# Causal mask of the row maxima moved from TensorE to VectorE, and the first mixture's combining merged into the second projection, in a two-layer transformer on one core

**Profiler page.** One profiled execution on the slowest core, in us unless ns is written; L12 is line 12 of the kernel. 1 busy time (PEld: TensorE's weight loads), 2 busy tenths in 40 slices (PEclk: granted clock), 3 DMA queues, 4 the chain that ended last, 5 costly groups with the idle time before them and its releaser, 6 DMA issues. The chain is left out here.

```text
span 3018.5 us, 48416 instructions
## 1 busy us (share of the span) xinstructions
PE 2481.3 (82%) x17035; PEld 1573.4 (52%) x17035; DVE 1602.2 (53%) x3042; ACT 1280.2 (42%) x2743; POOL 639.3 (21%) x1060
## 2 busy tenths in 40 slices
PE   4674999999876099999974869999999999993385
PEld 2341344444326099999972515555555555553353
DVE  4586767676625211111106577676776776723733
ACT  0241555555552033333322516565665665660032
POOL 7351333333332511111110000000000000001443
PEclk6685999999985599999996959999999999995577
DMA  4245433433202423323413761232233224005455
GB/s 114 80 144 133 72 65 66 71 66 65 52 13 50 132 86 102 118 94 103 131 43 125 244 104 33 40 62 44 39 51 53 39 38 68 16 12 125 104 149 193
DMA packets 215991, 252.11 MB, mean 84 GB/s; under 512 B 38332, under 2 KB 166284, under 8 KB 215621
## 3 DMA queue, kind: packets, MB, share of 16 engines
q1 hardware_dynamic: 172102, 168.60, 25.6%
q0 software_dynamic: 19776, 44.22, 4.8%
q10 hardware_dynamic: 23872, 36.19, 3.8%
HBM read 276.06 MB, written 87.74 MB: 121 GB/s over the span
## 5 line engine op out<-in xcount | busy, mean ns | idle before, releaser
L1019 ACT ACTIVATE attn_prob<-attn_ps_scores_and_out 128x512 f32<-128x512 f32 (+3 forms) x1792 | 880.4, 554 | 697.7 <-PE attn_ps_scores_and_out L932 374.3
L737 DVE CUSTOM_DVE_ANT_0 attn_junk<-attn_ps_aux,all_bias_strip 128x1024 bf16<-128x1024 f32 x512 | 617.1, 1223 | 217.8 <-PE attn_ps_aux L715 212.8
L715 PE MATMUL attn_ps_aux<-attn_k_rows,attn_q_rows 96*128 96x512 bf16 (+3 forms) x1792 | 529.3, 377 | 91.9 <-DMA attn_k_rows<-qk_parts 70.2
L932 PE MATMUL attn_ps_scores_and_out<-attn_q_rows,attn_k_rows 122*128 122x512 bf16 (+4 forms) x1792 | 563.1, 361 | 16.5 <-ACT attn_prob L1019 13.1
L731 DVE TENSOR_REDUCE attn_mx<-attn_ps_aux 128x1 f32<-128x640 f32 (+6 forms) x352 | 351.2, 1024 | 125.9 <-PE attn_ps_aux L718 124.4
L939 PE MATMUL attn_ps_scores_and_out<-all_band,all_ident_r 128*128 128x192 f32 (+2 forms) x1280 | 339.7, 360 | 0.0
L715 PEld LDWEIGHTS attn_ps_aux<-attn_k_rows,attn_q_rows 96*128 96x128 bf16 x1792 | 134.9, 100 | 378.8 <-issue 105.7
L1551 ACT ACTIVATE experts_hidden<-experts_ps_hidden,kept_b 128x128 f32<-128x128 f32 x568 | 162.6, 368 | 346.4 <-PE experts_ps_hidden L1504 346.4
L939 PEld LDWEIGHTS attn_ps_scores_and_out<-all_band,all_ident_r 128*128 128x128 f32 x1280 | 244.6, 193 | 71.9 <-issue 0.5
L968 PE MATMUL attn_ps_scores_and_out<-attn_prob,attn_v 128*32 128x256 f32 x4096 | 274.1, 385 | 0.7 <-ACT attn_prob L1019 0.7
L1504 PEld LDWEIGHTS experts_ps_hidden<-experts_xT_tile,experts_w 128*128 128x128 f32 x2272 | 266.5, 193 | 6.8 <-DMA experts_w<-L_ffn_W 3.2
(11 more groups left out here) (236 smaller groups left out, 2553.2 us busy)
## 6 DMA issues: line engine op xcount, KB each, us to landing
experts_w<-L_ffn_W ACTq DMA_DIRECT2D x142, 1024.0 KB
qk_parts<-proj_part SPq DMA_DIRECT2D x192, 128.0 KB, 2.3
attn_q_rows<-qk_parts SPq DMA_DIRECT2D x192, 128.0 KB, 4.2
attn_k_rows<-qk_parts SPq DMA_DIRECT2D x192, 128.0 KB, 6.7
v_rows<-proj_v_stage SPq DMA_DIRECT2D x16, 1024.0 KB, 4.7
attn_v<-v_rows SPq DMA_DIRECT2D x32, 512.0 KB, 8.2
combine_y_rows<-y_rows SPq DMA_DIRECT2D x24, 512.0 KB, 7.9
experts_x_tile<-x_rows SPq DMA_DIRECT2D x71, 128.5 KB, 2.1
```

What stands on the lines that cost most here:

```text
L715: mm = pe.matmul(cols[:, h, k0:k1], qst[g % G][0:PROD, j + h, qt * P:(qt + 1) * P], kst[g % G][0:PROD, j + h, k0:k1], start=True, stop=True)
L737: dve.tensor_tensor_reduce(junk[:, n % 4, :], bank, t.bias_strip[:, at:at + S], 1.0, NEG, ALU.add, ALU.max, mx[:, g % 2, c:c + 1]).then_in ...
L932: mm = pe.matmul(bank, kst[g % G][0:KS, j, kt * P:(kt + 1) * P], qst[g % G][0:KS, j, q0:q1], start=True, stop=True)
L1019: act.activation(prob[:, n % PROB_SLOTS, at:512], psS[:, n % S_SLOTS, at:512], ACT.Exp).then_inc(probs_ready, 1)
```

**Timings so far.**

| what | value |
|---|---|
| median of 3 runs | 3018.98 us (3018.92 to 3019.36) |
| the profiled execution's own time / its span | 3020.23 us / 3018.5 us |
| granted TensorE clock, mean | 0.88 |
| busy: PE / VectorE / ScalarE / GpSimd | 2481.3 / 1602.2 / 1280.2 / 639.3 us |

**Reference program.**

```python
h = L0_tok(x)
h = h + L0_attn(layernorm(h))   # 16 heads of 16, rope, causal softmax
h = h + L0_ffn(layernorm(h))    # 8 experts, top 2, hidden 1024, gelu; y weighted by the gate
h = h + L1_attn(layernorm(h))   # 16 heads of 16, bias by distance, not causal
h = h + L1_ffn(layernorm(h))    # 32 experts, top 1, hidden 64
# causal: scores = where(tril(ones), scores, -inf); attn = softmax(scores)
```

**Patch.** Attention 0 has no mask matmul any more: VectorE reads the scores and adds an f32 mask of 1024 columns (zeros, and the triangle in the last 128) within `tensor_tensor_reduce`, one instruction per head. For layer 0 the combining becomes part of the phase of projection 1. Loads are issued by ScalarE; GpSimd weights the first choice and adds `h`; VectorE adds the second choice, takes moments and inverse per block of four tiles, two blocks ahead. The subtraction for `part2` moves from VectorE to GpSimd in layer 1. The combining of layer 1 keeps its own phase.

```diff
@@ -384,10 +384,13 @@
     dve.wait_ge(stats_ready, 2 * TILES)
 
 
-def dve_moments(dve, chain, t, n, var_ready, root_ready, tiles=slice(0, TILES), count=1):
-
+def dve_variance(dve, chain, t, n, var_ready, tiles):
     chain(dve.tensor_copy(t.mean[:, tiles], t.mv[:, tiles, 0]))
     dve.tensor_scalar(n.var[:, tiles], t.mv[:, tiles, 1], EPS, None, ALU.add).then_inc(var_ready, 1)
+
+
+def dve_inverse(dve, chain, t, n, var_ready, root_ready, tiles, count):
+
     dve.wait_ge(var_ready, count)
     dve.wait_ge(root_ready, count)
 
@@ -399,6 +402,11 @@
     chain(dve.reciprocal(inv, inv))
 
 
+def dve_moments(dve, chain, t, n, var_ready, root_ready, tiles=slice(0, TILES), count=1):
+    dve_variance(dve, chain, t, n, var_ready, tiles)
+    dve_inverse(dve, chain, t, n, var_ready, root_ready, tiles, count)
+
+
 def project(nc, t, a, layer):
 
@@ -406,8 +414,14 @@
     W = LT * P
     NP = B * S // W
     rope = layer == 0
+    K = MOE0.top
     with ExitStack() as own:
         sb, ps = buffers(nc, own, f"proj{layer}")
+        if not rope:
+            rows = sb("y_rows", [P, NP, K, LT, D])
+            first = sb("first_choice", [P, 2, LT, D])
+            n = moment_buffers(sb)
+            y_src = t.y_rows[0][0:K * B * S, :].rearrange("(k n p) d -> k n p d", k=K, p=P)
         xn = sb("xn", [P, 2, LT, D])
         xT = sb("xT", [P, 2, DT, W])
@@ -477,6 +494,13 @@
                         act.wait_ge(part_out[1], 16 * 4 * p)
                     act.activation(part[1][:], rest[:], ACT.Copy).then_inc(split2, 1)
 
+                if not rope:
+                    for p in range(NP):
+                        for k in range(K):
+                            act.dma_start(rows[:, p, k], y_src[k, p * LT:(p + 1) * LT].rearrange("n p d -> p n d")
+                                          ).then_inc(rows_in[p], 16)
+                    for p in range(2):
+                        act_moments(act, n, var_ready, root_ready, slice(p * LT, (p + 1) * LT), p + 1)
                 move_x(0)
                 if rope:
                     act.wait_ge(v_set, 2)
@@ -508,6 +532,8 @@
                     if not rope:
                         act.wait_ge(raw_ready, 4 * (p + 1))
                     act.activation(part[0][:], rot[:] if rope else raw[:, p % 2], ACT.Copy).then_inc(split1, 1)
+                    if not rope and p + 2 < NP:
+                        act_moments(act, n, var_ready, root_ready, slice((p + 2) * LT, (p + 3) * LT), p + 3)
                 second_part(NP - 1)
 
@@ -526,7 +552,37 @@
                         dve.wait_ge(part_out[2], 16 * 4 * p)
                     dve.tensor_tensor(part[2][:], rest[:], part[1][:], ALU.subtract).then_inc(split3, 1)
 
-                norm(0)
+                chain = Chain(dve, chain_sem)
+
+                def combine_block(p):
+
+                    tiles = slice(p * LT, (p + 1) * LT)
+                    dve.wait_ge(first_added, p + 1)
+                    for c in range(LT):
+                        j = p * LT + c
+                        dve.scalar_tensor_tensor(out=t.h[:, j, :], in0=rows[:, p, 1, c, :],
+                                                 scalar=t.weight[:, 1, j:j + 1], in1=first[:, p % 2, c, :],
+                                                 op0=ALU.mult, op1=ALU.add).then_inc(added, 1)
+                    for c in range(LT):
+                        j = p * LT + c
+                        dve.wait_ge(added, j + 1)
+                        dve.bn_stats(n.stats[:, j, :], t.h[:, j, :]).then_inc(stats_ready, 1)
+                    for c in range(LT):
+                        dve.wait_ge(stats_ready, 2 * LT * p + c + 1)
+                        dve.bn_aggr(t.mv[:, p * LT + c, :], n.stats[:, p * LT + c, :]).then_inc(stats_ready, 1)
+                    dve.wait_ge(stats_ready, 2 * LT * (p + 1))
+                    dve_variance(dve, chain, t, n, var_ready, tiles)
+
+                def norm_block(p):
+                    dve_inverse(dve, chain, t, n, var_ready, root_ready, slice(p * LT, (p + 1) * LT), p + 1)
+                    norm(p)
+
+                if rope:
+                    norm(0)
+                else:
+                    combine_block(0)
+                    norm_block(0)
+                    combine_block(1)
                 if rope:
                     dve.wait_ge(tables_in, 32)
                 else:
@@ -534,8 +590,12 @@
                     dve.tensor_scalar(t.bqk[:, 0, :], t.bqk[:, 0, :], 0.25, None, ALU.mult).then_inc(scaled, 1)
                     dve.wait_ge(v_set, 2)
                 for p in range(NP):
-                    if p + 1 < NP:
+                    if p + 1 < NP and rope:
                         norm(p + 1)
+                    if p + 1 < NP and not rope:
+                        norm_block(p + 1)
+                    if p + 2 < NP and not rope:
+                        combine_block(p + 2)
                     if rope:
                         cols = slice(p % 2 * W, (p % 2 + 1) * W)
                         c = cos[:, cols].rearrange("p (o w) -> p o w", o=1).to_broadcast([P, 2, W])
@@ -549,7 +609,7 @@
                         if p:
                             dve.wait_ge(rest_ready, p)
                         dve.tensor_tensor(rot[:, :, 0, :], m[0][:], m[1][:], ALU.subtract).then_inc(even_ready, 1)
-                    if p:
+                    if p and rope:
                         third_part(p - 1)
                     if not rope:
@@ -565,7 +625,8 @@
                         dve.wait_ge(odd_ready, p + 1)
                     dve.tensor_tensor(rest[:], rot[:] if rope else raw[:, p % 2], part[0][:], ALU.subtract
                                       ).then_inc(rest_ready, 1)
-                third_part(NP - 1)
+                if rope:
+                    third_part(NP - 1)
 
             @block.gpsimd
@@ -573,6 +634,31 @@
                 pool.memset(vst[:, :, :, HD:32], 0.0).then_inc(v_set, 1)
                 pool.wait_ge(v_set, 1)
                 pool.memset(vst[:, :, :, HD:HD + 1], 1.0).then_inc(v_set, 1)
+                def first_choice(p):
+                    pool.wait_ge(rows_in[p], 16 * K)
+                    if p >= 2:
+                        pool.wait_ge(added, LT * (p - 1))
+                    for c in range(LT):
+                        j = p * LT + c
+                        pool.tensor_scalar(first[:, p % 2, c, :], rows[:, p, 0, c, :], t.weight[:, 0, j:j + 1], None,
+                                           ALU.mult).then_inc(weighted, 1)
+                    pool.wait_ge(weighted, LT * (p + 1))
+                    pool.tensor_tensor(first[:, p % 2], first[:, p % 2], t.h[:, p * LT:(p + 1) * LT, :], ALU.add
+                                       ).then_inc(first_added, 1)
+
+                def third_part(p):
+                    pool.wait_ge(split2, p + 1)
+                    if p:
+                        pool.wait_ge(part_out[2], 16 * 4 * p)
+                    pool.tensor_tensor(part[2][:], rest[:], part[1][:], ALU.subtract).then_inc(split3, 1)
+
+                if not rope:
+                    for p in range(NP):
+                        first_choice(p)
+                        if p >= 2:
+                            third_part(p - 2)
+                    third_part(NP - 2)
+                    third_part(NP - 1)
                 if rope:
                     pool.wait_ge(tables_in, 32)
@@ -633,9 +719,8 @@
     with ExitStack() as own:
         sb, ps = buffers(nc, own, f"attn{layer}")
         if causal:
-            mask = sb("mask", [P, P], BF16)
-        else:
-            junk = sb("junk", [P, 4, S], BF16)
+            mask = sb("mask", [P, S])
+        junk = sb("junk", [P, 4, S], BF16)
         qst = [sb(f"q_rows{g}", [P, GH, S], BF16) for g in range(G)]
@@ -714,9 +799,6 @@
                     k1 = min(w, k0 + 512)
                     mm = pe.matmul(cols[:, h, k0:k1], qst[g % G][0:PROD, j + h, qt * P:(qt + 1) * P],
                                    kst[g % G][0:PROD, j + h, k0:k1], start=True, stop=True)
-                if causal:
-                    mm = pe.matmul(cols[:, h, qt * P:w], t.ident_bf[:], mask[:], start=False, stop=True,
-                                   skip_group_check=True)
             return mm
 
@@ -727,15 +809,14 @@
             qt, j, heads = jobs[i]
             w, cols = job_columns(i, bank)
             c = j * KT + qt
-            if causal:
-                dve.tensor_reduce(mx[:, g % 2, c:c + (heads - 1) * KT + 1:KT], cols[:, :, 0:w], AX, ALU.max
-                                  ).then_inc(aux_free, 1)
-            else:
-                at = S - P - P * qt
-                if n >= 4:
-                    dve.wait_ge(aux_free, n - 3)
-                dve.tensor_tensor_reduce(junk[:, n % 4, :], bank, t.bias_strip[:, at:at + S], 1.0, NEG,
-                                         ALU.add, ALU.max, mx[:, g % 2, c:c + 1]).then_inc(aux_free, 1)
+            at = S - P - P * qt
+            if n >= 4:
+                dve.wait_ge(aux_free, n - 3)
```

(74 more changed lines are left out.)

**Forecast.** The prediction took TensorE to set attention 0's pace and charged the merged phase for GpSimd's work per block. From 3019 us it took 24 for attention and 12 net for the merged phase: 2983 us, range 2960 to 3002.

**Outcome.** New time over old: 1.0126, so slower.

The changed kernel took 3050.66 us (median of 4 runs, 3046.3 to 3055.74) beside 3018.95 us before: the medians are 31.7 us apart. The ratio on record, which is not the quotient of these two medians, is 1.0126 with a 95% interval of 1.0106 to 1.0146; of 3019 us that is some 38 us. The profiled execution took 3055.74 us, its span is 3053.9 us; the profiled execution of the kernel before took 35.5 us less.

A forecast was written before the change was run, and what follows sets the result against it.

The forecast's parts named there:

- the 12 us that it counted as gained in the merged phase: Layer 1's mixture and second projection: 24 us from starting earlier, less 8 for longer periods and 4 for the last subtraction.
- the prediction's 6.4 us: Merged phase: GpSimd's subtraction of 2048 columns takes about 6.4 us, from 3.2 us for 1024; VectorE took 2.29.
- The early start: Start of projection 1: only two blocks are combined first, so the first move of x comes near 1606, 24 us earlier.
- The 4 us that it charged for the last subtraction: End of projection 1: the last subtraction, moved to the slower GpSimd, gives back 4 us.
- 8 us for a period near 12.3: Merged phase: GpSimd's 11.6 us per block stretches the period from 11.2 to near 12.3 us, costing 8 us.
- the term of 24 us: Attention 0: TensorE sets the pace; removing 512 mask matmuls saves 31 us of the array, 24 us gained after VectorE's waits.
- the 7 us for VectorE: Attention 0: the part of the 31 us lost to waits for free banks, as VectorE needs 2 to 4 us more per group.
- The way to the other side: GpSimd, slowed by VectorE, takes 16 us per block and VectorE's smaller instructions erase attention's gain: 3028 us; slower 0.03.

**Why the prediction was wrong.**

**The main cause: GpSimd's program order closed a loop through four engines.** In the merged phase GpSimd does, for block p, the first choice of the mixture (weights and adds), and then the subtraction that yields the third bf16 part of q and k of block p-2, before it may begin the first choice of block p+1. VectorE in turn must combine block p+2 before it stages the values and takes `rest` (what the first bf16 part leaves of q and k) of block p, and only then normalizes block p+2. The subtraction waits for ScalarE's second part, that stands behind ScalarE's move of x, and that waits for the normalization. So one block costs the sum of the chain and not the longest engine's work: normalization to second part 5.4 us, GpSimd's subtraction 4.1, first choice 6.1, VectorE's combining and statistics 3.6, values and rest 3.5, inverse 1.0, together 23.7 us, against 11.2 us before. The seven distances between the eight blocks took 142.7 us instead of 78.8. With nothing altered but the subtraction's place in GpSimd's program, one block later, the kernel took 3004.5 us instead of 3050.7, and the stage, from the first load of expert rows to the start of attention 1, was 159.1 us long instead of 201.6 (159.4 before the change). With only the merged phase and the old attention the kernel took 1.0128 times the time of before.

**The step that failed: comparing loads instead of walking the order.** The prediction added up GpSimd's work per block (11.6 us), set it beside the old period of 11.2 us, and charged 8 us for all seven periods; they cost 63.9 us more than before. So the 12 us that it counted as gained in the merged phase became 42.2 us lost. The work was even less than it said: 4.07 us for the subtraction, not 6.4, and 3.62 + 2.34 us for the first choice, not 5, together 10.0 us. GpSimd was idle 13.6 us in every turn. The Trainium skill's "GPSIMD Engine Reference" (section "Elementwise — side-by-side cycle accounting") gives 4497 ns for a two-input float32 addition of 2048 columns; the trace has 4070 ns here with a bf16 output, so the page is nearer than the prediction's 6.4 us. That was twice the 3.2 us that a sum of 1024 columns took at the median in projection 0, where VectorE and GpSimd work side by side; the shortest there took 2.34 us, as in the merged phase. Neither number explains the result.

**The early start held.** ScalarE's sixteen load issues took 18.07 us, ScalarE's first square root for the normalization came at 1593.2 us, 19.4 us behind the first load, and the first `rest` came 22.7 us sooner after it than before the change; the prediction had said 24. The 4 us that it charged for the last subtraction were 0.9: from the last `rest` to attention 1 it took 14.8 us instead of 13.9.

**"8 us for a period near 12.3"** would have been short even in the better order. With the subtraction one place later the period was 14.1 us, 20 us more than before over seven. There the two engines overlap and delay each other: four combining instructions took 5.49 us instead of 1.67, and a VectorE instruction on 4 columns 2.10 us instead of 0.16. The Trainium skill's "GPSIMD Engine Reference" says under "Key points" that GpSimd shares its SBUF interfaces with VectorE, with contention for VectorE instructions with two SBUF inputs or in a 2-port mode; the trace agrees: the instructions just named have two SBUF inputs, while the additions for the values, which have one input in PSUM, took 1.41 us beside GpSimd's work as without it. A copy of 4 columns with one input took 2.33 us instead of 0.17; in which mode it ran no run shows. With the subtraction back on VectorE the period was 12.3 us, the stage 146.3 us and the kernel 2988.0 us, 0.99 of before. So 13 us net in this phase, the size that was forecast, was to be had, but with the subtraction where it had been.

**Attention: the term of 24 us was mis-sized.** The prediction priced a mask matmul at 0.06 us of the array, 31 us for all 512, took TensorE's busy share of 92% as proof that it sets the pace, and took off 7 us for VectorE. With the 512 matmuls left out and nothing put in their place the kernel gained 15 us (ratio 0.9949, interval 0.9932 to 0.9967), and with VectorE adding the mask 9 us (0.997, 0.9952 to 0.9987). In the traces attention 0 took 636.9 us before, 626.8 without the matmuls and 627.0 with the mask on VectorE. So the matmuls were worth 10 to 15 us and not 31, and the 7 us for VectorE do not show at all. Half of the priced time or more was not the pace: TensorE's busy time fell by 10 us in a window of 500 us while VectorE and ScalarE were busy as long as before, and TensorE's waits for a bank that VectorE still reduces grew from 13.3 to 18.6 us, and to 24.8 us with VectorE's larger share. That TensorE, in program order, waits at the next job for part of what it saved at one fits this but is argued, and whether 0.06 us is the right price of one matmul was not tested by itself. Between the two variants no difference is shown: their intervals overlap, and one plain reduction per head without mask took 0.996 and 627.6 us of attention 0.

**The way to the other side** was named and priced at 3028 us, with GpSimd's rate as its mechanism and a chance of 0.03. The measured 3050.7 us is beyond it, by a mechanism that was not on the list, and GpSimd's rate was not it, since with its work unchanged and only its order altered the loss was gone; the range of 2960 to 3002 us was far too narrow for a phase whose program order was new on four engines.

**What to carry to other kernels.**

When work moves to an engine that already has a place in a pipeline, write down each engine's program for one block and follow the waits once round, before adding up loads: in-order engines turn "behind" into "waits for". If the sum round the loop is greater than the busiest engine's share, shift one item by a block; here that one move was worth some 45 us. A busy share of 92% does not prove that an engine sets the pace: here about half or less of the time that was to be taken out of it came back.

**What was unexpected of the hardware.**

- GpSimd and VectorE hold each other up, and not in proportion to their work: some instructions of one wait out an instruction of the other. VectorE instructions on 4 columns took 2.10 and 2.33 us (0.16 and 0.17 alone) and ended within 0.03 us of a GpSimd instruction. A `rest` took 4.13 us instead of 2.28, ending 2.16 us behind GpSimd's sum. It goes the other way too: GpSimd's sum of 1024 columns took 4.30 us instead of 2.34 beside a `rest` of 2.28.
- The stalled loop also cost TensorE its clock: over 1642 to 1737 us the granted clock was 0.79 after and 0.94 before. Behind 11.4 us without a matmul the eight transposes of a block took 1.94 us at a granted clock of 0.50 (1.2 GHz); before the change, behind matmuls without a gap, they took 1.04 us at 1.00 (2.4 GHz). That is 0.9 us of the 23.7.
